# Last two shared-expert chunks as one body of 512 tokens, with all weighted sums on VectorE

**Profile.** The page is one execution under the profiler, slowest core; times in us unless marked ns, Lnnn a source line. Parts: engine busy times, 40 slices in busy tenths (PEclk is TensorE's granted clock), DMA queues, the critical chain, the costliest instruction groups (busy, mean ns, idle before and its releaser), DMA issues.

```text
span 287.6 us, 5998 instructions
## 1 busy us (share of the span) xinstructions
PE 273.4 (95%) x2042; PEld 265.1 (92%) x2042; DVE 224.8 (78%) x512; ACT 188.9 (66%) x391; POOL 112.1 (39%) x131
## 2 busy tenths in 40 slices
PE   7899999999999769999999999999999999999993
PEld 6888999999898669999999999999999999999992
DVE  2687797887899897989798695969779596928396
ACT  3788878969869354748384866849486775725270
POOL 2395764967667657600004040230404022044031
PEclk9999999999999999999999999999999999999998
DMA  7950349820202212260917547191934724011804
GB/s 223 353 215 2 110 145 324 309 93 0 73 3 91 94 37 76 69 220 2 291 73 220 170 133 266 34 320 52 265 120 154 249 64 128 3 32 44 268 26 146
DMA packets 27095, 39.53 MB, mean 137 GB/s; under 512 B 6671, under 2 KB 20518, under 8 KB 27072
## 3 DMA queue, kind: packets, MB, share of 16 engines
q1 hardware_dynamic: 24736, 35.10, 38.2%
q0 software_dynamic: 1920, 3.86, 3.9%
q10 hardware_dynamic: 416, 0.27, 0.3%
HBM read 29.58 MB, written 10.52 MB: 139 GB/s over the span
## 4 chain that ended last, share of the span: by engine, by line
PE 73%; DVE 12%; ACT 8%; issue 2%; DMA 2%; POOL 1%; SPq 0%; DVEq 0%; POOLq 0%
PE bank L861 67%; DVE h_lo L1271 4%; PE bank L1188 2%; DVE h_hi L1482 2%; PE bank L1174 2%; DMA raw<-in_attw 2%; DVE res L1578 1%; ACT xn L596 1%; ACT num L668 1%; ACT den L665 1%; PE bank L884 1%; PE bank L1227 1%; PE bank L992 1%; POOL o_lo L490 1%; DVE slot L1380 1%
## 5 line engine op out<-in xcount | busy, mean ns | idle before, releaser
L553 POOL DMA_INDIRECT ybuf<-yw,to_row x24 | 27.0, 1123 | 70.9 <-ACT yw L810 66.0
L1482 DVE CAST h_hi<-h 128x320 fp32r<-128x320 f32 (+1 forms) x96 | 30.4, 316 | 29.2 <-ACT h L690 28.9
L1271 DVE TENSOR_TENSOR h_lo<-h,h_hi 128x320 fp32r<-128x320 f32 (+1 forms) x96 | 47.5, 495 | 3.3
L861 PE MATMUL bank<-h_hi,ew_hi 128*128 128x320 f32 x128 | 40.7, 318 | 0.0
L861 PE MATMUL bank<-xe_hi,ew_hi 128*128 128x320 f32 x128 | 39.8, 311 | 0.0
L861 PE MATMUL bank<-xe_hi,ew_lo 128*128 128x320 f32 x128 | 39.6, 309 | 0.0
L861 PE MATMUL bank<-h_lo,ew_hi 128*128 128x320 f32 x128 | 39.6, 309 | 0.0
L861 PE MATMUL bank<-h_hi,ew_lo 128*128 128x320 f32 x128 | 39.6, 309 | 0.0
L861 PE MATMUL bank<-xe_lo,ew_hi 128*128 128x320 f32 x128 | 39.6, 309 | 0.0
L1271 DVE TENSOR_TENSOR ew_lo<-raw,ew_hi 128x1024 fp32r<-128x1024 f32 x32 | 39.0, 1221 | 0.2
L690 ACT ACTIVATE h<-bank,bexp 128x320 f32<-128x320 f32 x64 | 32.0, 529 | 8.9 <-PE bank L861 5.3
(11 more groups left out here) (213 smaller groups left out, 834.4 us busy)
## 6 DMA issues: line engine op xcount, KB each, us to landing
raw<-in_wch SPq DMA_DIRECT2D x36, 512.0 KB, 5.8
xbuf<-pre SPq DMA_DIRECT2D x1, 2580.0 KB, 12.0
ybuf<-pre SPq DMA_DIRECT2D x1, 2048.0 KB, 16.7
yk<-ybuf SPq DMA_DIRECT2D x4, 512.0 KB, 5.6
xg<-xbuf SPq DMA_DIRECT2D x8, 224.0 KB, 4.0
raw<-in_attw SPq DMA_DIRECT2D x6, 256.0 KB, 5.5
raw_ad<-in_adw SPq DMA_DIRECT2D x9, 160.0 KB
res<-in_x SPq DMA_DIRECT2D x4, 256.0 KB, 6.6
```

The source lines that it names most:

```text
L553: g.indirect_dma_start(out=ybuf, out_offset=bass.IndirectOffsetOnAxis(ap=idx, axis=0), in_=yw[par][0:n, j, :], in_offset=None, bounds_chec ...
L861: ins = pe.matmul(dst, w, m, start=start and n == 0, stop=stop and n == len(pairs) - 1)
L1271: return v.tensor_tensor(dst, src, hi, ALU.subtract)
L1482: v.tensor_copy(h_hi[:, m, 0:n], src[:, 0:n]).then_inc(h_hi_done, 1)
```

**Old kernel.**

| | before |
|---|---|
| time, median of 3 runs | 290.56 us (289.97 to 290.87) |
| profiled execution, own time | 289.41 us |
| its span in the trace | 287.6 us |
| granted TensorE clock, mean | 0.997 |
| PE busy | 273.4 us (95%) |
| DVE busy | 224.8 us (78%) |
| ACT busy | 188.9 us (66%) |
| POOL busy | 112.1 us (39%) |
| HBM traffic | 40.1 MB, 139 GB/s over the span |

**Reference program.**

```
top_p, top_i = lax.top_k(softmax(xt @ gate_w), 2)          # xt: 1024 x 256
for k in range(2):
    buf = zeros(8, 160, 256).at[e, pos].set(xt)            # up to 160 rows for each expert
    y = gelu(buf @ w1 + b1) @ w2 + b2 + gelu(buf @ wd) @ wu
    out = out + y[e, pos] * keep * w                       # weighted by top_p
sh = gelu(xt @ sw1 + sb1) @ sw2 + sb2 + gelu(xt @ swd) @ swu   # shared: 256 -> 1024 -> 256, rank 32
out = x + out + 0.2 * sh
```

**Patch.** Bodies TAIL and TAIL + 1 become one body of 512 tokens. Its first layer runs whole (nine groups of six matmuls with 512 columns, where there were eighteen groups with 256), and then the second layer, 128 tokens at a time in banks 3 and 4 by turns. The Gelu outputs go where the last expert's `raw` weights were, and the halves where its `ew_hi` and `ew_lo` were. ScalarE's multiplications and GpSimd's additions of the last four tiles go away: VectorE adds all sixteen weighted tiles with its fused multiply-add, those of tiles 0 to 3 between the shared sums of tiles 4 and 5, those of tiles 4 to 7 between the sums of tiles 5 and 6. The turning of the last expert's results stays behind the second group, which now has 512 columns.

```
--- before.py
+++ after.py
@@ -69,6 +69,7 @@
 NG = MH + 1
 FIRST = 2
 TAIL = FIRST + E
+S2 = 2 * S
 ROUNDS = ((0, 4), (4, 6), (6, 8))
 
 
@@ -200,7 +201,8 @@
         yk = sb("yk", [P, 2, NT, D], F32, ffn)
         yw = [sb(f"yw{i}", [P, ST, D], F32, ffn) for i in range(2)]
         h_hi, h_lo = sb("h_hi", [P, MH, SLOTS], F32R, ffn), sb("h_lo", [P, MH, SLOTS], F32R, ffn)
-        h32 = [sb(f"h32_{i}", [P, SLOTS], F32, ffn) for i in range(NG)]
+        h32_all = sb("h32_all", [P, NG * SLOTS], F32, ffn)
+        h32 = [h32_all[:, i * SLOTS:(i + 1) * SLOTS] for i in range(NG)]
         a_st = sb("a_st", [AP3, SLOTS], F32R, ffn)
         ew_hi = [sb(f"ew_hi{q}", [P, CH], F32R, ffn) for q in range(4)]
         ew_lo = [sb(f"ew_lo{q}", [P, CH], F32R, ffn) for q in range(4)]
@@ -259,8 +261,6 @@
         y_sent = [sem(f"y_sent{i}") for i in range(2)]
         yk_ld = [sem(f"yk_ld{i}") for i in range(2)]
         prob_ready = sem("prob_ready")
-        rows_weighted = sem("rows_weighted")
-        rows_summed = sem("rows_summed")
         combined = sem("combined")
         stored = sem("stored")
 
@@ -283,6 +283,24 @@
             kept = lambda ap: ap.rearrange("p g (s x) -> p g s x", s=2)[:, :, :, c:c + HD]
             return (kept(dst[half, j::2, :]),
                     kept(ps[BANK[AT[("tkv", b, j)]]][half, :].rearrange("p (g x) -> p g x", g=4)))
+
+        def tail_cols(m):
+            return slice((m % 2) * S2, (m % 2) * S2 + S2)
+
+        def tail_hi(m):
+            return ew_hi[m // 2][:, tail_cols(m)]
+
+        def tail_lo(m):
+            return ew_lo[m // 2][:, tail_cols(m)]
+
+        def tail_h32(m):
+
+            if m < MH:
+                return raw[m // 2][:, tail_cols(m)]
+            return h32_all[0:AP3, 0:S2]
+
+        def tail_a_st():
+            return xe_lo[:, :, :].rearrange("p k n -> p (k n)")[0:AP3, 0:S2]
 
         def down_copies():
 
@@ -422,7 +440,7 @@
                     eng.dma_start(yk[:, k, tiles, :], yview[:, k, tiles]).then_inc(yk_ld[part], 16)
             oview = out.rearrange("b (t p) d -> p (b t) d", p=P)
 
-            for tiles, added, shared in ((slice(0, 4), 2, 4), (slice(4, 6), 4, 6), (slice(6, 7), 5, 7), (slice(7, 8), 6, 8)):
+            for tiles, added, shared in ((slice(0, 4), 2, 4), (slice(4, 6), 4, 6), (slice(6, 7), 4, 7), (slice(7, 8), 4, 8)):
                 eng.wait_ge(combined, added)
                 eng.wait_ge(sh_evac, shared)
                 eng.dma_start(oview[:, tiles], res[:, tiles, :]).then_inc(stored, 16)
@@ -562,10 +580,6 @@
 
             for e in range(1, E + 1):
                 expert(e, e % 2, 32 * ((e - 1) // 2) + 32)
-
-            for n, t in enumerate(range(NT // 2, NT)):
-                eng.wait_ge(rows_weighted, 2 * n + 2)
-                g.tensor_tensor(yk[:, 0, t, :], yk[:, 0, t, :], yk[:, 1, t, :], ALU.add).then_inc(rows_summed, 1)
 
 
         @block.scalar
@@ -838,17 +852,23 @@
                 expert(2 * i + 1, 1, 16 * i + 16, sent=16 * ST * i)
                 expert(2 * i + 2, 0, 16 * i + 32, sent=16 * ST * i)
             expert(E - 1, 1, 64, sent=16 * ST * 3, last=True)
-            gelu_groups(TAIL, range(2), S, shared_bias)
+            def gelu_tail(ms):
+
+                for m in ms:
+                    g0 = TAIL * NG + m
+                    eng.wait_ge(g1_full, g0 + 1)
+                    if m % 2 == 0 and m < MH:
+                        eng.wait_ge(w_lo[m // 2], E + 1)
+                    if m == MH:
+                        eng.wait_ge(h_split, TAIL * NG)
+                    if m < MH:
+                        a.activation(tail_h32(m), ps[m % 3][:, :], ACT.Gelu, bias=shared_bias[:, m:m + 1]).then_inc(gelu_done, 1)
+                    else:
+                        a.activation(tail_h32(m), ps[m % 3][0:AP3, :], ACT.Gelu).then_inc(gelu_done, 1)
+
+            gelu_tail(range(2))
             results(E - 1, 1, 16 * ST * 3)
-            gelu_groups(TAIL, range(2, NG), S, shared_bias)
-            gelu_groups(TAIL + 1, range(NG), S, shared_bias)
-
-            eng.wait_ge(prob_ready, 1)
-            eng.wait_ge(yk_ld[1], 32)
-            for t in range(NT // 2, NT):
-                for k in range(2):
-                    a.activation(yk[:, k, t, :], yk[:, k, t, :], ACT.Copy,
-                                 scale=prob[:, k, t:t + 1]).then_inc(rows_weighted, 1)
+            gelu_tail(range(2, NG))
 
 
         @block.tensor
@@ -1121,8 +1141,6 @@
                         eng.wait_ge(sh_evac, TT * (n - 1) + tt + 1)
                     else:
                         wait_bank(eng, 3 + tt)
-                    if body == TAIL:
-                        eng.wait_ge(y_evac, 2 * E)
                 for m in range(half * MH // 2, (half + 1) * MH // 2):
                     if tt == 0:
                         eng.wait_ge(h_split, body * NG + m + 1)
@@ -1232,14 +1250,33 @@
                 expert(2 * i + 1, 1, 32 * i + 64)
                 expert(2 * i + 2, 0, 32 * i + 64)
             expert(E - 1, 1, None, last=True)
-            shared_hidden(TAIL, 2, range(2))
+            def tail_hidden(ms):
+                hidden(TAIL, ms, S2, sw_hi, sw_lo, sdn_hi, sdn_lo,
+                       lambda k: xt_hi[:, k, S2:2 * S2], lambda k: xt_lo[:, k, S2:2 * S2])
+
+            def tail_out(i):
+
+                bank = ps[3 + i % 2]
+                if i < 2:
+                    eng.wait_ge(y_evac, 2 * E)
+                else:
+                    eng.wait_ge(sh_evac, 2 * TT + i - 1)
+                tok = slice(i * P, i * P + P)
+                for m in range(MH):
+                    if i == 0:
+                        eng.wait_ge(h_split, TAIL * NG + m + 1)
+                    c = (m % 4) * D
+                    mm(bank[:, 0:D], split3(tail_hi(m)[:, tok], tail_lo(m)[:, tok],
+                                            sw_hi[2 + m // 4][:, c:c + D], sw_lo[2 + m // 4][:, c:c + D]),
+                       start=m == 0, stop=False)
+                eng.wait_ge(h_split, TAIL * NG + NG)
+                pe.matmul(bank[:, 0:D], tail_a_st()[:, tok], sup[:, :], start=False, stop=True).then_inc(sh_full, 1)
+
+            tail_hidden(range(2))
             rows_out(E - 1)
-            shared_hidden(TAIL, 2, range(2, NG))
-            for tt, half in ((0, 0), (0, 1), (1, 0), (1, 1)):
-                shared_out(TAIL, 2, tt, half)
-            shared_hidden(TAIL + 1, 3, range(NG))
-            for tt, half in ((0, 0), (1, 0), (0, 1), (1, 1)):
-                shared_out(TAIL + 1, 3, tt, half)
+            tail_hidden(range(2, NG))
+            for i in range(2 * TT):
+                tail_out(i)
 
 
         @block.vector
@@ -1570,28 +1607,47 @@
             expert(E - 1, last=True)
 
 
-            def combine(k):
-
-                eng.wait_ge(yk_ld[0], 32)
-                for t in range(NT // 2):
+            def combine(part, k):
+
+                eng.wait_ge(yk_ld[part], 32)
+                for t in range(part * NT // 2, (part + 1) * NT // 2):
                     tok = res[:, t, :]
                     ins = v.scalar_tensor_tensor(tok, yk[:, k, t, :], prob[:, k, t:t + 1], tok, ALU.mult, ALU.add)
                 ins.then_inc(combined, 1)
-                eng.wait_ge(combined, k + 1)
-
-            split_groups(TAIL, range(NG), S)
-            add_shared(2, 2, range(TT))
+                eng.wait_ge(combined, 2 * part + k + 1)
+
+            def split_tail():
+
+                eng.wait_ge(y_full, 2 * E)
+                for m in range(NG):
+                    g0 = TAIL * NG + m
+                    eng.wait_ge(gelu_done, g0 + 1)
+                    if m < MH:
+                        v.tensor_copy(tail_hi(m), tail_h32(m)).then_inc(h_hi_done, 1)
+                        eng.wait_ge(h_hi_done, g0 + 1)
+                        low(tail_lo(m), tail_h32(m), tail_hi(m)).then_inc(h_split, 1)
+                    else:
+                        v.tensor_copy(tail_a_st(), tail_h32(m)).then_inc(h_hi_done, 1)
+                        eng.wait_ge(h_hi_done, g0 + 1)
+                        mid = slice(RANK, 2 * RANK)
+                        low(tail_a_st()[mid, :], tail_h32(m)[mid, :], tail_a_st()[mid, :]).then_inc(h_split, 1)
+
+            def add_tail(i):
+                eng.wait_ge(sh_full, 2 * TT + i + 1)
+                tok = res[:, 2 * TT + i, :]
+                v.scalar_tensor_tensor(tok, ps[3 + i % 2][:, 0:D], 0.2, tok, ALU.mult, ALU.add).then_inc(sh_evac, 1)
+
+            split_tail()
+            eng.wait_ge(sb2_added, B)
+            add_tail(0)
+            combine(0, 0)
+            combine(0, 1)
+            add_tail(1)
             eng.wait_ge(sh_evac, 3 * TT)
-            split_groups(TAIL + 1, range(3), S)
-            combine(0)
-            split_groups(TAIL + 1, range(3, NG), S)
-            combine(1)
-
-            for n, t in enumerate(range(NT // 2, NT)):
-                eng.wait_ge(rows_summed, n + 1)
-                v.tensor_tensor(res[:, t, :], yk[:, 0, t, :], res[:, t, :], ALU.add).then_inc(combined, 1)
```

(6 more changed lines are left out.)

**Forecast.** TensorE was taken to bound the tail until the last microseconds, with VectorE setting the end. An earlier last shared sum (2.3 us) and less store traffic (0.2 us) made 2.5 us in all: 288.0 us, between 287.2 and 289.1 us.

**Outcome.** Run time went down by 1.1%.

| | before | changed |
|---|---|---|
| time, median | 290.26 us (289.96 to 290.87, 4 runs) | 287.15 us (286.26 to 287.89, 4 runs) |
| profiled execution, own time | 289.41 us | 287.01 us |
| its span | 287.6 us | 285.2 us |
| PE / DVE / ACT / POOL busy | 273.4 / 224.8 / 188.9 / 112.1 us | 274.2 / 223.6 / 183.6 / 108.3 us |

The ratio is 0.9894, with a 95% interval from 0.9871 to 0.9918: faster by 3.1 us (2.4 to 3.7 us). The change in the medians was 2.7 us there.

The account below looks back on a forecast made before the run.

Parts of the forecast that it names:

- TensorE bounds the tail and VectorE sets the end: Behind the last expert: TensorE runs without a gap from 256.9 to about 282.6 us; VectorE's last shared sum ends at 284.98 us.
- The sums fit beside the second layer: VectorE in the tail: sixteen weighted tiles done by 280.7 us, last shared sum at 282.65 instead of 284.98 us, 2.3 us.
- TensorE ends 0.35 us sooner: First layer in the tail: 54 matmuls of 0.23 us replace 108 of 0.118 us, 12.4 instead of 12.7 us.
- The last store meets less traffic: End of the span: most tiles have left earlier, so the last store gains 0.2 us more.
- The way to the other side: Last expert's rows, turned 1.3 us later, return another 4 us later; VectorE ends near 284.8 us; no gain, about 290.5 us.

**Why the time fell, and where the prediction was off.**

**The main cause.** The kernel became 3.1 us faster (290.26 to 287.15 us; 2.9 us in the traces, from the last expert's adapter matmuls to the end) because the weighted sums of the routed rows (the experts' results, added to the output by VectorE) no longer stand between TensorE's end and the last shared sum. Before, the last shared sum ended 2.64 us behind the start of the last matmul, and now it ends 0.74 us behind. What does this is the order: both second layers run in one stretch of 12 us, and behind its first 2 us VectorE has no halves (the high and low parts of hidden values that TensorE reads) left to make. Before, VectorE was idle for most of the first body's second layer, when the rows were not loaded yet, and then had the second body's halves and all the sums to do in the last 13.5 us, of which it was busy for 13.1 us. In that stretch it had no idle time that another place of the sums within the old order could have used; no run tried such a placing. The changed kernel with its first layer in 256-column matmuls again kept 2.4 us of the 2.9 us, and the move of the last four tiles' sums from ScalarE and GpSimd to VectorE, the other part of the change, was worth nothing in either order. With the order kept and the weighted sums swapped behind the shared sum of tile 6, the tail was 1.65 us longer (28.1 to 29.75 us) with TensorE's stream unchanged.

**Before the change, TensorE bounds the tail and VectorE sets the end; behind it, the last shared sum waits for TensorE alone: right.** The last shared sum had to wait 1.88 us behind the last matmul's start for VectorE before; the chain of the changed kernel ends in TensorE's matmuls and one sum of 0.42 us.

**The sums fit beside the second layer: right.** The forecast put the four shared sums' ends at 273.5, 277.3, 281.1 and 282.65 us; the trace has 274.1, 277.9, 281.7 and 282.95 us, and its tail began 0.5 us later. Counted from the last matmul's start, the last sum's end was forecast to move up by 2.0 us and moved up by 1.9 us.

**Moving the sums to VectorE as such: no gain.** The prediction gave it no term of its own, and priced a weighted tile at 0.51 us late in the tail before and 0.42 us after. The sums put on VectorE in the old order took 290.2 us, a ratio of 0.9994 (0.9972 to 1.0017) to before. The new order with the sums left on ScalarE and GpSimd took 288.02 us beside 287.95 us of the changed kernel. In the old order VectorE pays in more tiles what it gains in speed; in the new order it has slack either way (0.78 or 0.46 us idle before the last sum).

**TensorE ends 0.35 us sooner: too small.** It was 0.65 us. The forecast took 54 matmuls of 512 columns at 0.23 us in place of 108 of 256 columns at 0.118 us, which is 0.32 us. The 0.23 us was read from two starts rounded to hundredths; in the changed kernel most groups of six take 1.36 us, so it is 0.227 us, and 108 x 0.118 - 54 x 0.227 = 0.5 us. With 256-column matmuls put back in the new order, TensorE's last matmul started 0.5 us later. The other 0.15 us came with the order (25.76 to 25.61 us from the last expert's adapter matmuls to the last matmul) and was not forecast. One piece of it may be that before the change the adapter's low half was done only at 280.65 us, just when TensorE came to it: its next tile started 0.20 us later, where 0.12 us is usual. With all sums on VectorE in the old order, where this half was ready 1.4 us sooner, TensorE's stream was 0.07 us shorter, which agrees; where the rest came from was not tested.

**The last store meets less traffic, 0.2 us: too small.** It was 0.37 us (2.62 to 2.25 us from the last sum to the end). Holding the first 512 KB store back until the weighted sums were all made, with nothing else changed, put the end 1.0 us later, so a full queue of stores is a cost of its own. Before the change the whole 1 MB of stores was issued from 2.2 us before the last sum's end on, which agrees; the 0.37 us by itself was not isolated.

**The sum, and the range: where the forecast failed.** The mechanism was right and two terms of the sum were too small: TensorE's (0.35 us forecast, 0.65 us measured) and the last store's (0.2 us forecast, 0.37 us measured). So 2.5 us was forecast where the tail gave 2.9 us. The forecast also counted from a median of 290.56 us of three runs; with a fourth it is 290.26 us. These make up 0.7 us of the 0.85 us between the 288.0 us forecast and the median of 287.15 us, which lies 0.05 us below the range; the rest is within the spread of the runs (286.26 to 287.89 us). By how little the range was missed, and on which side of its bound the median fell, is chance: the same kernel had a median of 287.95 us in another set of runs, within the range. What the forecast gave no term for is the spread ahead of the change: the part ahead of the tail differed by up to 2.7 us between traces (the last expert's adapter matmuls started at 256.1 to 258.8 us), and the range reached only 0.8 us down from 288.0 us.

**The way to the other side did not come.** The forecast named one way to no gain: the last expert's rows come back so late that VectorE waits for them. Their scatter to HBM did come 1.4 us later (issued first 4.06 us behind the last expert's adapter matmuls before, 5.49 us after), about as was forecast, but the loaded rows had landed near 276 us, VectorE began to add the last eight tiles at 277.91 us, and it never waited for rows.

**What to carry to other kernels.**

When the last engine of a chain has side work, ask where that work stands relative to the end of the busiest engine, not how long it takes: here eight weighted tiles cost nothing ahead of the third shared sum, and behind it they made the tail 1.65 us longer. Gathering the work that asks least of the other engines (the second layers) at the end of a kernel gives the helpers room, and the sums that need not wait for the last result go ahead of it. Start the large stores early as well, so that the last one is small and alone.

**What the runs showed of the hardware.**

**VectorE beside GpSimd.** In the kernel before, a low half of 256 columns took 0.42 us, and twice that from the moment GpSimd added rows. VectorE's timeline before the change:

```profile
277.51 0.42 DVE L1271 TENSOR_TENSOR h_lo<-h,h_hi 128x256 fp32r<-128x256 f32 x1
277.85 0.29 DVE L1482 CAST h_hi<-h 128x256 fp32r<-128x256 f32 x1
278.17 0.84 DVE L1271 TENSOR_TENSOR h_lo<-h,h_hi 128x256 fp32r<-128x256 f32 x1
278.94 0.83 DVE L1486 CAST a_st<-h 96x256 fp32r<-96x256 f32 x1
279.80 0.85 DVE L1271 TENSOR_TENSOR a_st<-h,a_st 32x256 fp32r<-32x256 f32 x1
280.68 0.85 DVE L1578 SCALAR_TENSOR_TENSOR res<-yk,prob,res 128x256 f32<-128x256 f32 x1
```

and GpSimd's:

```profile
277.86 3.38 POOL L568 TENSOR_TENSOR yk<-yk 128x256 f32<-128x256 f32 x4 [13.57 <-ACT yk L850]
```

Without GpSimd's additions the low half took 0.43 us and the cast 0.28 us. ScalarE was at work on the rows from 276.89 to 280.19 us; it slowed nothing before GpSimd began, and the weighted tile at 280.68 us, which ran beside GpSimd alone, took 0.85 us, where the three behind it, after GpSimd's end at 281.24 us, took 0.4 us each. The Trainium skill, "SBUF — State Buffer", "SBUF: two separate sides", has it that GpSimd and a VectorE instruction with two inputs in SBUF, or in a mode that uses two ports, hold a shared pair of ports in turns, each for a whole instruction. The trace agrees: VectorE's instructions then take as long as GpSimd's (3.38 us for four, 0.845 us each), whether they take 0.28 us alone, as the cast, or 0.42 us, as the low half.

**Spacing of float32r matmuls.** At a granted clock of 1.00, with a weight load for each matmul, it is 0.118 us for 256 columns and 0.227 us for 512. The Trainium skill, "TensorE: Matmul & The Clock Gate", "Wait — 56ns, not 53.3ns?", gives columns over 2.4 GHz plus about 2.5 ns for matmuls back to back, an estimate of 0.109 and 0.216 us by that page; the runs have some 10 ns more in each.

**The clock between attention and experts.** In two of the eight traces TensorE's granted clock fell behind a stretch in which the engine was busy for 8.2 of 10 us; in the other six it stayed at 1.00 behind the same stretch. The kernel with the sums one place later, by windows (stretch, length, PE busy, matmuls, granted clock, DMA share, GB/s):

```profile
90.00:100.00 10.00, 8.20 (x65) 1.00 0.35 126
100.00:110.00 10.00, 7.72 (x58) 0.86 0.11 41
```

and the changed kernel:

```profile
90.00:100.00 10.00, 8.19 (x64) 1.00 0.37 124
100.00:110.00 10.00, 7.72 (x66) 1.00 0.11 39
```

Its tail began at 257.1 us; the tails of the two traces with such a fall (0.86 and 0.83 in that stretch, so a part of it was at 1.2 GHz) began at 258.5 and 258.8 us (the second had a clock of 0.87 in its first 10 us as well), and the other six at 256.1 to 257.1 us. This lies far from the change, and it goes with a large part of the spread between executions that the traces show; why it falls in some executions only stays open.
